# A GNN layer stack: one of thirteen gathered edge columns fetched by TensorE, and the rows of two sums scattered chunk by chunk

### What does this kernel compute?

```python
out = segment_sum(norm[:, None] * x[row], col)                    # L1; L3 has x @ W, and the same sum
# L2
feat = typed_linear(x, ntype, W_typed)                            # h: 4 heads of 32
e = leaky_relu(h_l[src] + h_r[dst], 0.2)
alpha = segment softmax of e over dst
agg = segment_sum(h[src] * alpha[:, :, None], dst)
out = relu(agg.transpose(0, 2, 1).reshape(n, 128) + x @ W_res + b_res)
# after each layer
x = layernorm(x + out)
```

### What does the change do?

Only twelve of a step's thirteen columns are gathered (`GATHERED`). The source nodes of each step's thirteenth column are turned into rows and kept in DRAM. ScalarE loads such a row, spread over all partitions, subtracts the node number of each of the 25 tiles, squares, and takes Relu(1 - square): 25 one-hot matrices of 128 x 128. TensorE multiplies them with the typed rows, which stay in SBUF (`H_rows`), and ScalarE copies the result into the thirteenth place of the gathered buffer. It does so a step ahead.

The sums' rows are no longer stored in order and gathered at the end. Where each row has to go is worked out on TensorE and VectorE during the adjacency stage (`sum_places`, `sum_targets`); GpSimd scatters the blocks of a chunk when the chunk has been copied, rows that are no node's last sum go to a spare region, and two direct loads bring the halves back. The old computation of `last_sum_i` is removed.

```diff
+    GATHERED = J - 1
...
+    assert CH == 4 * 128 and LASTCH == 128
+    SBLK = -(-ASTEPS // 128)
+    SUM_BLOCKS = [[(n * CH // PAIR + q * 128, min(128, ASTEPS - n * CH // PAIR - q * 128), d) for q in range(max(1, min(CH, ACOLS - n * CH) // 256)) for d in range(PAIR)]
+                  for n in range(NCH)]
+    CHUNK_BLOCKS = [sum(len(blocks) for blocks in SUM_BLOCKS[n % 2:n + 1:2]) for n in range(NCH)]
...
+        src_rows_d = dram("src_rows_d", [ESTEPS + 6, 128])
+        sums_d = [dram(f"sums{k}_d", [PAD + PAIR * SBLK * 128, D]) for k in range(2)]
         h_d = dram("h_d", [PAD, D + H2])
...
+            sp.wait_ge(PV.sem, PV["cont read"])
+            sp.dma_start(src_rows_d[0:ESTEPS + 2, :], src_rows).then_inc(LS["rows_kept"], 16)
+            sp.dma_start(src_rows_d[ESTEPS + 2:, :], src_rows[0:4, :]).then_inc(LS["rows_kept"], 16)
             sp.wait_ge(consts_ready, 1)
...
                     sp.wait_ge(S["result"], t + 1)
-                    for table, tile in parts[t % 2]:
-                        sp.dma_start(table[t * 128:(t + 1) * 128, :], tile).then_inc(S[f"written{t % 2}"], 16)
-                for b in range(2):
-                    sp.wait_ge(S[f"written{b}"], 32 * ((NT + 1 - b) // 2))
+                    for table, tile in parts(t):
+                        sp.dma_start(table[t * 128:(t + 1) * 128, :], tile).then_inc(S["written"], 16)
+                sp.wait_ge(S["written"], 32 * NT)
...
-                    sp.dma_start(view(sums_d[k][n * CH:n * CH + w, :], "(q p) d -> p q d", p=128),
-                                 rows_out[n % 2][:, 0:w // 128, :]).then_inc(S[f"rows_stored{n % 2}"], 16)
+                for n in range(NCH - 2):
+                    sp.wait_ge(S["product"], done_chunks + n + 1)
+                    load(n + 2)
+                for b in range(2):
+                    sp.wait_ge(S[f"rows_stored{b}"], 16 * (k + 1) * CHUNK_BLOCKS[NCH - 2 + b])
+                for half, part in enumerate(halves):
+                    sp.dma_start(summed[:, part[0]:part[-1] + 1, :],
+                                 view(sums_d[k][part[0] * 128:(part[-1] + 1) * 128, :], "(t p) d -> p t d", p=128)).then_inc(S[f"final_landed{half}"], 16)
             adjacency_stores()
             sum_stores(0)
-            tile_tables(TS["typed"], [((h_d, hx2[b][:, 0:D + H2]), (hr_d, hx2[b][:, D + H2:])) for b in range(2)])
-
-            for b in range(2):
-                sp.wait_ge(hr_scattered[b], 16 * ((NT + 1 - b) // 2))
+            tile_tables(TS["typed"], lambda t: ((h_d, H_rows[:, t, 0:D + H2]), (hr_d, H_rows[:, t, D + H2:])))
+            sp.wait_ge(hr_scattered, 16 * NT)
             sp.dma_start(score_ends, view(hre_d[0:EDGES, :], "(p e) h -> p e h", p=128)).then_inc(score_ends_loaded, 16)
...
                 S = SS
-                for b in range(2):
-                    pool.wait_ge(S[f"rows_stored{b}"], 16 * ((NCH + 1 - b) // 2) * (k + 1))
-                for t in range(NT):
-                    nc.gpsimd.indirect_dma_start(out=summed[:, t, :], out_offset=None, in_=sums_d[k],
-                                                 in_offset=bass.IndirectOffsetOnAxis(ap=last_sum_i[:, t:t + 1], axis=0)).then_inc(S[f"final_landed{int(t in halves[1])}"], 16)
+                for n in range(NCH):
+                    pool.wait_ge(S["copied"], k * NCH + n + 1)
+                    for q, (s0, w, d) in enumerate(SUM_BLOCKS[n]):
+                        nc.gpsimd.indirect_dma_start(out=sums_d[k], out_offset=bass.IndirectOffsetOnAxis(ap=sum_to_i[0:w, d, s0 // 128:s0 // 128 + 1], axis=0),
+                                                     in_=rows_out[n % 2][0:w, q, :], in_offset=None).then_inc(S[f"rows_stored{n % 2}"], 16)
             def edge_steps(table, table_written):
...
                         pool.wait_ge(S[f"free{b}"], use)
-                        for j in range(J):
+                        for j in range(GATHERED):
...
             for t in range(NT):
                 pool.wait_ge(TS["typed"]["result"], t + 1)
                 nc.gpsimd.indirect_dma_start(out=hre_d, out_offset=bass.IndirectOffsetOnAxis(ap=first_edge_i[:, t:t + 1], axis=0),
-                                             in_=hx2[t % 2][:, D + H2:], in_offset=None).then_inc(hr_scattered[t % 2], 16)
-            for b in range(2):
-                pool.wait_ge(TS["typed"][f"written{b}"], 32 * ((NT + 1 - b) // 2))
...
                 for n in range(NCH):
-                    w = min(CH, ACOLS - n * CH)
                     act.wait_ge(S["turned"], done_chunks + n + 1)
                     if n >= 2:
-                        act.wait_ge(S[f"rows_stored{n % 2}"], 16 * (k * ((NCH + 1 - n % 2) // 2) + n // 2))
-                    nc.scalar.copy(view(rows_out[n % 2][:, 0:w // 128, :], "p q d -> p (q d)"), ps[2 + n % 2][:, 0:w]).then_inc(S["copied"], 1)
+                        act.wait_ge(S[f"rows_stored{n % 2}"], 16 * (k * CHUNK_BLOCKS[NCH - 2 + n % 2] + CHUNK_BLOCKS[n - 2]))
+                    rows, cols = SUM_BLOCKS[n][0][1], len(SUM_BLOCKS[n]) * D
+                    nc.scalar.copy(view(rows_out[n % 2][0:rows, :, :], "p q d -> p (q d)")[:, 0:cols], ps[2 + n % 2][0:rows, 0:cols]).then_inc(S["copied"], 1)
             sum_rows(0)
...
             S, H = LS, H2
+            def row_of(step, b):
+                nc.scalar.dma_start(src_row[b], view(src_rows_d[bass.ds(step, 1), :], "o e -> (o e)").partition_broadcast(128)).then_inc(S[f"row{b}"], 16)
+            def choose(step, b, use):
+                act.wait_ge(S[f"row{b}"], 16 * (use + 1))
+                for t in range(NT):
+                    last = nc.scalar.activation(chosen_by[b][:, t, :], src_row[b], ACT.Square, bias=minus_node[:, t:t + 1])
+                last.then_inc(S["apart"], 1)
+                act.wait_ge(S["apart"], use * 2 + b + 1)
+                row_of(step + 2, b)
+                flat = view(chosen_by[b], "p t e -> p (t e)")
+                nc.scalar.activation(flat, flat, ACT.Relu, bias=ones[:, 0:1], scale=-1.0).then_inc(S["chosen"], 1)
+            def put(b, use):
+                act.wait_ge(S["product"], use * 2 + b + 1)
+                act.wait_ge(S[f"free{b}"], use + 1)
+                nc.scalar.copy(gathered[b][:, GATHERED * (D + H2):], chosen_in[b]).then_inc(S["put"], 1)
+            act.wait_ge(LS["rows_kept"], 32)
+            act.wait_ge(S["ready0"], 1)
+            for b in range(2):
+                row_of(b, b)
+            for b in range(2):
+                choose(b, b, 0)
+            put(0, 0)
             for b in range(2):
                 nc.scalar.copy(index_cols[b], src_lanes[:, b * J:(b + 1) * J]).then_inc(S[f"index{b}"], 1)
             def pair(it):
                 for b in range(2):
-                    act.wait_ge(S[f"landed{b}"], (it + 1) * (16 * J))
+                    act.wait_ge(S[f"landed{b}"], (it + 1) * (16 * GATHERED))
                     nc.scalar.copy(index_cols[b], src_lanes[:, bass.ds(it * (2 * J) + (b + 2) * J, J)]).then_inc(S[f"index{b}"], 1)
                     act.wait_ge(S["diffs"], it * 2 + b + 1)
                     nc.scalar.activation(expd, diff, ACT.Exp).then_inc(S["exps"], 1)
+                    choose(it * 2 + b + 2, b, it + 1)
+                    put(1 - b, it + b)
             loop(act, EHALF, pair)
...
+                if n == PLACES_AT:
+                    for k in range(2):
+                        for c in range(SBLK):
+                            mm = nc.tensor.matmul(ps[4][:, k * SBLK + c:k * SBLK + c + 1], step_same[0:1, c * 128 + k:(c + 1) * 128 + k], ones_b[0:1, :], start=True, stop=True)
+                    mm.then_inc(AS["turned_same"], 1)
+                if n == PLACES_AT + 4:
+                    pe.wait_ge(AS["same_at"], 1)
+                    nc.tensor.matmul(ps[5][:, 0:SBLK], up_to[:, :], same_at[:, 0:SBLK], start=True, stop=True)
+                    nc.tensor.matmul(ps[5][:, SBLK:2 * SBLK], ones[:, :], same_at[:, 0:SBLK], start=True, stop=True).then_inc(AS["counted_same"], 1)
                 for j in range(AK):
...
                         if m >= 2:
                             pe.wait_ge(S["copied"], done_chunks + m - 1)
-                        for q in range(w // 128):
-                            mm = nc.tensor.transpose(ps[2 + m % 2][:, q * 128:(q + 1) * 128], merged[m % 2][:, q * 128:(q + 1) * 128], ident[:, :])
+                        for q, (s0, w, d) in enumerate(SUM_BLOCKS[m]):
+                            at = s0 - m * CH // PAIR
+                            mm = nc.tensor.transpose(ps[2 + m % 2][0:w, q * D:(q + 1) * D], merged[m % 2][:, PAIR * at + d:PAIR * (at + w):PAIR], ident[:, :])
                         mm.then_inc(S["turned"], 1)
...
+            def choose(b, use):
+                pe.wait_ge(LS["chosen"], use * 2 + b + 1)
+                for t in range(NT):
+                    mm = nc.tensor.matmul(chosen_in[b], chosen_by[b][:, t, :], H_rows[:, t, 0:D + H2], start=(t == 0), stop=(t == NT - 1))
+                mm.then_inc(LS["product"], 1)
```

(112 more changed lines are left out.)

### Where does the old version spend its time?

How to read it: one execution, slowest core, us unless ns; L and a number is a source line. 1 busy time by engine, 2 the same in 40 slices (tenths; PEclk the granted TensorE clock), 3 DMA queues, 4 the chain that set the end, 5 groups by cost and what they waited for, 6 DMA issues and landing times.

```text
span 3315.7 us, 34455 instructions
## 1 busy us (share of the span) xinstructions
PE 1366.7 (41%) x10277; PEld 1061.6 (32%) x10309; DVE 2162.1 (65%) x4909; ACT 678.8 (20%) x1482; POOL 1711.6 (52%) x1798
## 2 busy tenths in 40 slices
PE   2677766666566526465569350000000000000892
PEld 1466666665455526344434130000000000000442
DVE  2499899966666638689940376676767667676104
ACT  1343333334343313135510010000000000000001
POOL 0577777777777650000000257777777777763002
PEclk7777777767777758765579785555555555555996
DMA  3666665555555520024455123333333333332541
GB/s 93 204 186 190 188 196 186 191 186 186 183 186 188 181 69 1 0 61 133 127 206 213 46 55 109 109 109 108 108 109 109 111 117 109 109 104 59 222 166 43
DMA packets 232238, 435.65 MB, mean 131 GB/s; under 512 B 61143, under 2 KB 159318, under 8 KB 229670
## 3 DMA queue, kind: packets, MB, share of 16 engines
q1 hardware_dynamic: 160688, 260.78, 22.0%
q0 software_dynamic: 70144, 171.26, 20.0%
q10 hardware_dynamic: 1270, 1.80, 0.2%
HBM read 271.17 MB, written 162.52 MB: 131 GB/s over the span
## 4 chain that ended last, share of the span: by engine, by line
PE 31%; POOL 23%; DVE 22%; issue 15%; DMA 5%; SPq 2%; ACT 1%; DVEq 0%; POOLq 0%; ACTq 0%
POOL zone L692 17%; PE ps L1157 9%; PE ps L976 8%; PE ps L1037 7%; DVE zone L1736 5%; DMA zone<-h_d,zone 4%; POOL zone L654 3%; DVE zone L1737 2%; DVE zone L1462 2%; DVE zone L1842 2%; PE ps L988 2%; POOL zone L679 1%; PE ps L1130 1%; DVE zone L1459 1%; PE ps L1001 1%
## 5 line engine op out<-in xcount | busy, mean ns | idle before, releaser
L654 POOL DMA_INDIRECT zone<-kv_d,T_ends x830 | 791.5, 954 | 354.2 <-issue 247.5
L692 POOL DMA_INDIRECT zone<-h_d,zone x806 | 764.9, 949 | 246.5 <-issue 236.6
L679 POOL DMA_INDIRECT zone<-sums_d,last_sum_i x50 | 48.9, 979 | 746.8 <-DMA sums_d<-hn 732.2
L1186 PE MATMUL ps<-ident,zone 128*4 128x128 f32 x1 | 0.4, 375 | 1032.8 <-DVE zone L1859 1032.8
L976 PE MATMUL ps<-R,zone 128*128 x1664 | 300.0, 355 | 209.5 <-issue 190.1
L976 PEld LDWEIGHTS ps<-R,zone 128*128 128x128 f32 x1664 | 281.2, 263 | 221.7 <-issue 221.7
L1157 PE MATMUL ps<-zone 128*128 128x512 bf16 (+1 forms) x1472 | 303.3, 365 | 95.7 <-DVE zone L1750 94.4
L1186 PEld LDWEIGHTS ps<-ident,zone 128*4 128x4 f32 x1 | 0.1, 82 | 1033.0 <-DVE zone L1859 1033.0
L1037 PE MATMUL ps<-zone 128*128 128x136 f32 x1664 | 274.6, 322 | 47.2 <-issue 43.9
L1037 PEld LDWEIGHTS ps<-zone 128*128 128x128 f32 x1664 | 246.5, 222 | 75.7 <-issue 60.6
L1847 DVE TENSOR_TENSOR ps<-zone,ps 128x132 f32<-128x132 f32 x806 | 241.0, 299 | 27.5
(11 more groups left out here) (436 smaller groups left out, 2615.2 us busy)
## 6 DMA issues: line engine op xcount, KB each, us to landing
zone<-adj_d SPq DMA_DIRECT2D x18, 3200.0 KB, 10.6
parts_d<-zone SPq DMA_DIRECT2D x104, 544.0 KB
state_att<-zone SPq DMA_DIRECT2D x62, 884.0 KB, 3.8
adj_d<-zone SPq DMA_DIRECT2D x18, 1600.0 KB, 7.3
zone<-labels_d SPq DMA_DIRECT2D x52, 512.0 KB, 6.8
zone<-kv_d,T_ends POOLq DMA_INDIRECT x830
zone<-h_d,zone POOLq DMA_INDIRECT x806, 2.6
kv_d<-zone SPq DMA_DIRECT2D x25, 128.0 KB, 1.7
```

The costliest lines, as they stand in the source:

```text
L654: nc.gpsimd.indirect_dma_start(out=ring_slots[:, h % RING, at, :], out_offset=None, in_=kv_d, in_offset=bass.IndirectOffsetOnAxis(ap=edge_ ...
L692: nc.gpsimd.indirect_dma_start(out=gathered[b][:, j * w:(j + 1) * w], out_offset=None, in_=table, in_offset=bass.IndirectOffsetOnAxis(ap=i ...
```

### What were the times without the change?

| | before |
|---|---|
| median of 3 runs | 3319.64 us (3314.7 to 3325.94) |
| profiled execution: its time | 3317.47 us |
| profiled execution: its span | 3315.7 us |
| busy: VectorE, GpSimd, TensorE, ScalarE | 2162.1, 1711.6, 1366.7, 678.8 us |
| the chain that ended last | PE 31%, POOL 23%, DVE 22%, issue 15%, DMA 5% |
| GpSimd's gathers of the second attention (L692) | 806, 949 ns each |
| first gather of the second attention, first edge scores | 1965.93 us, 1985.98 us |
| product stages of the two sums | 1697 to 1847 us, 3076 to 3227 us |

### What happened to the run time?

Run time went down by 2.8%.

The changed kernel took 3230.03 us (median of 4 runs, 3227.24 to 3231.28); beside it the kernel before took 3322.79 us (median of 4 runs, 3314.70 to 3328.64). The ratio is 0.9721, 95% interval 0.9698 to 0.9745: 2.8% faster. The profiled execution's span fell from 3315.7 to 3227.7 us, by 88.0.

The account below looks back on a forecast made before the run. GpSimd's gathers were taken to bound the second attention loop. Loop -78, later start +21, sums' ends -38 and small operations +3 made -92 us, hence 3228 us, range 3203 to 3265.

Parts of the forecast that it names:

- The loop is bound by GpSimd's issue: Second attention loop: one gather fewer in each of 62 steps, at 1.255 us apiece, removes 78 us.
- ScalarE fits, narrowly: Second attention loop: ScalarE's work, waits and handshakes take about 14 us beside twelve gathers' 15.05 us a step.
- Its largest term: ScalarE in each loop step: 25 squares of 128 columns, at most 0.311 us each, 7.8 us together.
- The Relu: ScalarE in each loop step: one Relu of 3200 columns, 3.1 us from the slope between 128 and 1024 columns.
- TensorE lies beside it: Second attention loop: 25 products a step under 0.35 us each, below 9 us, run beside ScalarE's work.
- The later start: Loop prologue: indices copied only after two choices and a put, first gather near 1987 instead of 1965.93, +21 us.
- The sums' ends: Ends of both sums: scatters and two loads replace 25 gathers, about -20 us in one and -18 in the other.
- the number of scatters at the end: End of a sum: two scatters, their landing and two 0.8 MB loads need some 16 us instead of 37.
- The new small operations: New small operations for places and rows: +3 us.

### Why was the prediction right, and where its terms were off?

The main cause of the 2.8% is that GpSimd issues twelve gathers a step instead of thirteen while nothing else becomes the limit. With the thirteenth gather put back and the choice (the 25 squares and the Relu on ScalarE, and TensorE's products) taken out, the kernel took 3286.2 us instead of 3230.0: the exchange gives 56 us, its late start included. The rest, about 31 us, is nearly all in the shorter ends of the two sums by the trace; no run has the sums' change alone. The prediction gave 3228 us and 3230.0 was measured; the direction held in every large term, but four terms were off by 3 to 7 us and partly cancelled, and the kernel before alone varied by 14 us from run to run. That the total came within 2 us is therefore partly luck.

- **The loop is bound by GpSimd's issue.** The prediction divided busy plus idle time by the number of gathers, 1.255 us, and took 62 of them off: -78 us. Measured: the loop went from 1025.5 to 944.0 us, -81.6, with a gather every 1.249 us. With the thirteenth gather put back the loop took 1023.4 us. Of the 3.6 us beyond the forecast about 2.4 come from the start: before, four gathers ran while VectorE scanned the scores and took 1.4 to 1.9 us; after the change the scan was over when they began.
- **ScalarE fits, narrowly.** The prediction put its work at about 14 us in a step of 15; it was 13.4. Its largest term, 25 squares, was taken at 0.311 us from the mean of an exponential's record; the squares' records read 0.387 us, and yet they follow each other every 0.296 us. Priced by their records they would take 9.7 us instead of 7.4. The Relu was put at 3.1 us, where the slope between the two rows used gives 3.2, and took 2.96. Four more squares in each choice (1.26 us a step) cost nothing, 3230.6 us; eight more (2.4 us) made the kernel 3277.7 us and left ScalarE without any wait for a landing. So the margin lies between; ScalarE's wait for the landings puts it at about 1.6 us a step (65.5 us in 40 steps).
- **What one square costs.** The squares' own records show 387 ns and a distance of 296 ns. The Trainium skill, "ScalarE: Activation LUTs", section "What ACT_TABLE_LOAD costs", gives an activation with a pointer as its bias about 280 ns plus 0.833 ns a column, and says that two in a row overlap by about 93 ns. For 128 columns that makes 387 ns alone and 294 in a row; the trace agrees with both.
- **TensorE lies beside it.** Below 9 us was forecast for the 25 products of a step, each taken at 0.35 us from the mean and the idle time of one record. In fact a product makes two records (3,000 in 60 steps), and they overlap: 485.5 us busy over 60 steps is 8.1 us a step. The bound held, but only because the two errors cancelled. TensorE's granted clock in the loop was 0.72 on average, between the two levels of 1.2 and 2.4 GHz, where it had been 0.50 (1.2 GHz) with TensorE idle. The higher clock shortened nothing that the loop waits for: TensorE itself waited 429.8 us for ScalarE between 1990 and 2900 us.
- **The later start was underestimated.** The prediction gave back 21 us; it was 25.5. The two choices ahead of the loop took 21.4 us as forecast, but ScalarE waited 5.6 us for the first row, and a first gather at 1987 us, as forecast, had left at most about 2 us for that. With the index copies moved ahead of the choices the kernel took 3203.6 us: this term is no price of the idea, only of the order of ScalarE's work. It also shows best that GpSimd's first gather sets the end, since the gathers began 27.8 us earlier, ScalarE's first copy into the gathered buffer only 2.5 us, and the loop still ended 24.7 us sooner.
- **The sums' ends.** Forecast were -20 us for the second and -18 for the first, measured -16.4 and -14.3. In the second the distance from the last chunk's copy to the second half's addition shrank about as forecast, 36.9 to 17.1 us, but counted from the first product of that sum the copy ended 3.5 us later. The step that failed is the number of scatters at the end: two were counted behind the last copy, as if GpSimd were free by then. The last three chunks are copied within 7 us, and their ten scatters take 1.27 us each, one behind the other, so that the last of them ends 5.8 us after the last copy, in both sums. The chain that ended last runs through these scatters. Of the 3.5 us, 1.8 lie behind the products, where the copy now waits 1.69 us for its buffer; that wait alone delays nothing, as GpSimd still has scatters to issue. The other 1.7 us lie in the products of the second sum (0.1 in the first). Its first 49 products took 13.5 us instead of 12.0, as TensorE's granted clock in the first 5 us was 0.50 (1.2 GHz) instead of 0.74 on average. That stretch took 11.9 to 13.5 us over the six kernels profiled; why it differs stays open.
- **The new small operations cost less.** +3 us was forecast for the places and rows; up to the first product of the first sum the two kernels differ by 0.1 us (-1.2 and then +1.3).

In sum: -81.6 + 25.5 - 30.7 and -1.2 of the rest make -88.0, where -92 was forecast.

### What carries over to other kernels?

Where an engine issues one call after another without a gap, price a call by busy plus idle time over the count, and handing one call in thirteen to idle engines gives back just that, as long as their whole chain between two landings is shorter than what remains. Their chain can include an engine that they wait for in between, as ScalarE does here for VectorE. How close they are to becoming the limit is read from their wait for the landing: here 1.6 us a step, and about 1.3 us of added work vanished in it while 2.4 did not. Work put ahead of a loop can cost a third of what the loop gains; what releases the first call of the limiting engine should be issued before it.

### What did the runs show of the hardware that was not expected?

- ScalarE's squares of 128 columns: 387 ns in each record, one every 296 ns. A group's mean overstates small operations in a row; busy time over count does not.
- GpSimd's gathers take 0.94 us, but 1.4 to 2.5 us under VectorE's scans of 806 columns. In the loop VectorE's large multiplication (L1946), which reads one operand from PSUM, left them at 0.94. The Trainium skill, "GPSIMD Engine Reference", section "8. Key points", says that GpSimd shares its SBUF interfaces with VectorE and contends with instructions that have two SBUF inputs. The trace agrees in this pair; no run here separates it from other causes.
- A row of 512 bytes spread from DRAM to 128 partitions landed in 2.9 us in the median of 66 loads. Of the first two, issued together, ScalarE could use the first only 5.6 us after its issue; the slowest load took 7.8.
